# Graph attention: node groups of 2,048 edges in place of supertiles of 1,024

## The edit

Two supertiles become one node group of 2,048 edges (196 groups, a window of 128 nodes each). Both halves share the small node operations, the running maximum, alpha, and one accumulation in PSUM with one merge. The mask is made and subtracted half by half. The leaky maximum is taken before the exponential: ScalarE writes 0.01 times the masked score into `psS`, VectorE takes the larger of this and the score, and one exponential per half follows. The lag between weights and merge is two groups instead of three supertiles, and VectorE scores both halves of group q+2 behind the window of group q. `dbc` and `ubc` keep two buffers of 1,024, now one per half. TensorE no longer has a second accumulator bank.

```diff
-            def step(k, s):
-                t, n, r = RING * k + s, RING * k + (s - RING + LAG + 2), (s + LAG) % 2
-                store_scores(n, r)
-                load_dst(n, r)
-                spread_scores(n, r)
...
+            def pair(turn, i, q, odd, stored, last):
+                for h in range(2):
+                    store_scores(2 * q + h, 2 * odd + h)
+                for h in range(2):
+                    load_dst(2 * q - 2 + h, h)
+                    spread_scores(stored, h, 2 - 2 * odd + h)
...
+                for h in range(2):
+                    sp.wait_ge(v_free[2 * i + h], turn + (1 if i == RING // 2 - 1 else 0))
+                    load_ef(RING * turn + 2 * i + h, 2 * i + h)
```

ScalarE, one window:

```diff
-                    nc.scalar.activation(psS[:, :], dbc[:, s % 2, :], ACT.Square, bias=nbias[:, 0:1], scale=FAR).then_inc(sq_done, 1)
...
-                    nc.scalar.activation(zs[:, :], um[:, :], ACT.Exp, bias=ebias[:, 1:2], scale=SLOPE)
-                    nc.scalar.activation(zb[:, :], um[:, :], ACT.Exp, bias=ebias[:, 0:1]).then_inc(e_done, 1)
+                    nc.scalar.activation(psS[:, :], dbc[:, 0, :], ACT.Square, bias=nbias[:, 0:1], scale=FAR).then_inc(sq_done[0], 1)
+                    act.wait_ge(um_done[0], G)
+                    nc.scalar.activation(psS[:, :], dbc[:, 1, :], ACT.Square, bias=nbias[:, 0:1], scale=FAR).then_inc(sq_done[1], 1)
+                    act.wait_ge(wn1, G)
+                    act.wait_ge(um_done[1], G)
+                    nc.scalar.activation(psS[:, :], um[:, 0:ST], ACT.Identity, bias=wnode[:, 4:5], scale=SLOPE).then_inc(low_done[0], 1)
+                    act.wait_ge(lr_done[0], G)
+                    nc.scalar.activation(psS[:, :], um[:, ST:DT], ACT.Identity, bias=wnode[:, 4:5], scale=SLOPE).then_inc(low_done[1], 1)
...
+                    rescale(G)
+                    weights_out(G, 0)
                     weights_out(G, 1)
+                    for i in range(2):
+                        act.wait_ge(lr_done[i], G)
+                        nc.scalar.activation(e1[:, i * ST:(i + 1) * ST], um[:, i * ST:(i + 1) * ST], ACT.Exp, bias=nn[:, 0:1]).then_inc(e_done[i], 1)
```

VectorE, one window and the scores behind it:

```diff
-                nc.vector.tensor_tensor(e1[:, :], zb[:, :], zs[:, :], ALU.max).then_inc(mx_done, 1)
...
+                    dve.wait_ge(u_in[0], 16 * q + 16)
...
+                    for h in range(2):
+                        dve.wait_ge(low_done[h], G)
+                        nc.vector.scalar_tensor_tensor(um[:, h * ST:(h + 1) * ST], um[:, h * ST:(h + 1) * ST], wnode[:, 3:4], psS[:, :],
+                                                       ALU.add, ALU.max).then_inc(lr_done[h], 1)
                     merge(G)
...
+                for h in range(2 if left >= 3 else 1 if left == 2 else 0):
+                    n = 2 * q + 4 + h
...
+                    score(n, s, turn, y_steps)
+                    dve.wait_ge(u_out[2 * odd + h], 16 * stored)
+                    dve.wait_ge(prod_done, n - 3)
+                    edge_score(2 * odd + h).then_inc(u_done, 1)
```

TensorE, one window:

```diff
+                pe.wait_ge(pt[0], G)
+                pe.wait_ge(merged, G + 1)
+                multiply(0, sv)
+                pe.wait_ge(pt[1], G)
+                multiply(1, sv)
                 if turns:
-                    pe.wait_ge(mx_done, G)
-                    pe.wait_ge(pt[0], G)
-                    turn(0)
...
+                    for i in range(2):
+                        pe.wait_ge(e_done[i], G + 1)
+                        turn(i)
```

More of the change, by code:

```diff
@@ L30 @@
 RING = 10
-LAG = 3
-BEHIND = 2
-AHEAD = 3
+LAG = 2
+AHEAD = 4
 F = 64
@@ L59, in graph_attention @@
     assert 0 < NR <= 4 and OCT >= 4 and OCT % 2 == 0 and E >= ST
-    assert YT * YS == PAIRS and 2 * PAIRS == NB and YS <= RING and YT < TURNS - 1
+    assert YT * YS == PAIRS and 2 * PAIRS == NB and sum(Y_STEPS) == YS and YT < TURNS - 1 and NT % 2 == 1
     chunks = [(b, min(CB, NB - b)) for b in range(0, NB, CB)]
@@ L104, in graph_attention @@
         ubc = sb("ubc", [P, 2, ST])
-        dnone = sb("dnone", [P, ST - PL * J], I32)
+        dnone = sb("dnone", [P, ST], I32)
         trip = sb("trip", [1, TC * P * 2], I32)
[L108 to L111, removed]
+        lowf = sb("lowf", [P, NQ, 2])
+        nidbias = sb("nidbias", [P, NQ])
+        half = sb("half", [P, NQ, 2])
+        keep = sb("keep", [P, NQ, 2])
         low = sb("low", [P, TC, 2])
@@ L157, in graph_attention @@
         u_in = [sem(f"u_in{r}") for r in range(2)]
-        u_out = sem("u_out")
+        u_out = [sem(f"u_out{r}") for r in range(4)]
         idx_in = [sem(f"idx_in{s}") for s in range(RING)]
@@ L276, in _ @@
                 sp.dma_start(wo_xx[i * F:(i + 1) * F, i * F:(i + 1) * F], w_out[0:F, :]).then_inc(w_in, 16)
-            for s in range(3):
+            for s in range(4):
                 load_ef(s, s)
@@ L285, in _ @@
             sp.dma_start(bounds_f.rearrange("(c p) k -> p c k", p=P), bf[:, :, :]).then_inc(bounds_out, 16)
-            for s in range(3, 6):
+            for s in range(4, 6):
                 load_ef(s, s)
@@ L292, in _ @@
+            for n in range(4):
                 store_scores(n, n)
-                spread_scores(n, n)
+            for h in range(2):
+                spread_scores(1, h, h)
             for s in range(6, RING):
                 load_ef(s, s)
[L296 to L299, removed]
-            def step(k, s):
-                t, n, r = RING * k + s, RING * k + (s - RING + LAG + 2), (s + LAG) % 2
-                store_scores(n, r)
-                load_dst(n, r)
-                spread_scores(n, r)
[L306 to L311, removed]
+            def pair(turn, i, q, odd, stored, last):
[4 more added lines that the diff above has]
+                    spread_scores(stored, h, 2 - 2 * odd + h)
+                ahead = (2 * i + AHEAD) % RING
+                if not last or 2 * i + AHEAD < RING:
+                    for h in range(2):
+                        sp.wait_ge(h_in[ahead + h], 16 * J * (turn + (1 if 2 * i + AHEAD >= RING else 0)))
+                        load_src(RING * turn + 2 * i + AHEAD + h, ahead + h)
+                elif 2 * i + AHEAD == RING:
+                    sp.wait_ge(h_in[0], 16 * J * TURNS)
+                    sp.dma_start(srcs[0:PL, 0, :], src[full * ST:E].rearrange("(p j) -> p j", j=J).bitcast(U32)).then_inc(idx_in[0], 16)
+                for h in range(2):
+                    sp.wait_ge(v_free[2 * i + h], turn + (1 if i == RING // 2 - 1 else 0))
+                    load_ef(RING * turn + 2 * i + h, 2 * i + h)
@@ L313, in _ @@
+            for h in range(2):
+                store_scores(4 + h, h)
+            for h in range(2):
+                load_dst(2 + h, h)
+                spread_scores(1, h, 2 + h)
             for s in range(AHEAD):
@@ L315, in _ @@
                 load_src(RING + s, s)
[L316 to L330, removed]
+            with sp.Fori(0, (TURNS - 2) // 2) as kk:
+                for h in range(2):
+                    for i in range(RING // 2):
+                        n = RING // 2 * (1 + h) + i - 2
+                        pair(2 * kk + 1 + h, i, RING * kk + n, n % 2, RING // 2 * kk + (n - 1) // 2 + 1, False)
@@ new lines, in _ @@
+            for k in range(1 + (TURNS - 2) // 2 * 2, TURNS):
+                for i in range(RING // 2):
+                    q = RING // 2 * k + i - 2
+                    pair(k, i, q, q % 2, (q - 1) // 2 + 1, k == TURNS - 1)
+            last_pair = NQ - 1
+            for q in (last_pair - 2, last_pair - 1, last_pair):
+                odd = q % 2
+                for h in range(2 if q < last_pair else 1):
+                    store_scores(2 * q + h, 2 * odd + h)
+                for h in range(2):
+                    load_dst(2 * q - 2 + h, h)
+                    spread_scores((q - 1) // 2 + 1, h, 2 - 2 * odd + h)
+                if q == last_pair - 2:
@@ L370, in _ @@
                 gather(s, P)
[L371 to L383, removed]
+            arrived, freed_last = pool.alloc_register("arrived"), pool.alloc_register("freed_last")
+            with pool.Fori(1, TURNS) as k:
+                pool.reg_mov(arrived, 16 * k + 16)
+                pool.reg_mov(freed_last, k + 1)
+                indices = pool.snap(arrived)
+                for s in range(RING):
+                    freed = k if s < RING - 2 else pool.snap(freed_last)
+                    pool.wait_ge(pool_step, 2)
+                    pool.wait_ge(idx_in[s], indices)
+                    pool.wait_ge(v_free[s], freed)
+                    gather(s, P)
             pool.wait_ge(idx_in[0], 16 * TURNS + 16)
@@ L480, in pass_on, with node_group @@
                 act.reg_add(g, g, 1)
-            def supertile(k, s, ahead):
-                t = RING * k + s
+            def node_group(q, arrived, ahead):
                 act.reg_mov(low_block, act.snap(coming[0]))
@@ L487, in supertile @@
                 windows = act.snap(count, min_val=1, max_val=NB)
[L488 to L491, removed]
```

(174 more changed lines are left out.)

196 lines of the change are left out of this document (87 added, 109 removed).

## What the kernel has to compute

```python
h_src, h_dst = nfeats[src], nfeats[dst]
e = leaky_relu(concat([h_src, h_dst, efeats]) @ W_attn + b_attn, negative_slope=0.01)[:, 0]
m = concat([h_src, efeats]) @ W_ne
ex = exp(e - segment_max(e, dst)[dst])
alpha = ex / segment_sum(ex, dst)[dst]
z = segment_sum(alpha[:, None] * m, dst)
out = relu(concat([nfeats, z]) @ W_out)
x = layernorm(x + out)
```

## Baseline

| what | value |
|---|---|
| profiled execution | 4886.2 us, span 4884.4 us |
| PE, DVE, ACT, POOL busy | 43%, 54%, 47%, 71% of the span |
| gathers (L365) | 3,128, mean 1093 ns, 908.5 us between them by "issue" |
| prod, u (L621, L625) | 391 each, 1226 and 1220 ns |
| max of exponentials (L694) | 392, 1224 ns |
| masked maximum um (L735) | 391, 1221 ns |
| mask psS, exponentials zs, zb on ACT | 391 each, 1117, 1132, 1133 ns |
| granted TensorE clock | 0.652 of full |
| DMA | mean 129 GB/s, 628.94 MB |

### Its profile

The page is one execution under the profiler, slowest core; times in us unless marked ns, Lnnn a source line. Parts: engine busy times, 40 slices in busy tenths (PEclk is TensorE's granted clock), DMA queues, the critical chain, the costliest instruction groups (busy, mean ns, idle before and its releaser), DMA issues.

```text
span 4884.4 us, 64908 instructions
## 1 busy us (share of the span) xinstructions
PE 2095.1 (43%) x10260; PEld 1944.3 (40%) x10261; DVE 2615.5 (54%) x4868; ACT 2272.5 (47%) x4123; POOL 3444.1 (71%) x3149
## 2 busy tenths in 40 slices
PE   0444444443444444344444443434444434344446
PEld 0434444443433334344333443433434434343346
DVE  5555455554555545555555554545555546455556
ACT  0555455544544444444444444544444545444453
POOL 6677777777777777777777777777777777777751
PEclk8666666666666666666666666666666666666666
DMA  5444445554544445445444544544455445454541
GB/s 114 123 131 130 130 130 130 133 138 120 141 130 130 134 127 137 123 135 136 130 130 130 139 132 119 142 130 130 130 130 141 130 120 149 122 135 129 139 120 53
DMA packets 759572, 628.94 MB, mean 129 GB/s; under 512 B 608412, under 2 KB 608796, under 8 KB 759332
## 3 DMA queue, kind: packets, MB, share of 16 engines
q1 hardware_dynamic: 646164, 519.51, 35.8%
q0 software_dynamic: 100096, 102.60, 12.6%
q10 hardware_dynamic: 13072, 4.80, 0.5%
HBM read 621.58 MB, written 4.81 MB: 128 GB/s over the span
## 4 chain that ended last, share of the span: by engine, by line
issue 29%; DVE 21%; another core or an unknown queue 21%; DVEq 14%; ACT 10%; ACTq 4%; PE 1%; POOL 0%
DVE u L625 5%; DVE e L694 5%; DVEq L749 3%; DVE prod L621 3%; ACT psS L498 2%; DVE acc L687 2%; DVEq L716 2%; ACT zs L507 2%; DVEq L687 1%; ACT zb L508 1%; DVE bounds L739 1%; ACTq L512 1%; ACT acc L470 1%; ACT pT L460 1%
## 5 line engine op out<-in xcount | busy, mean ns | idle before, releaser
L365 POOL DMA_INDIRECT V<-in_x_dram,srcs x3128 | 3418.8, 1093 | 1319.5 <-issue 908.5
L855 PE MATMUL psT<-ident,e 128*128 128x128 f32 x3136 | 826.8, 415 | 2730.2 <-DVE e L694 1760.1
L855 PEld LDWEIGHTS psT<-ident,e 128*128 128x128 f32 x3136 | 600.1, 217 | 2876.6 <-DVE e L694 1850.6
L861 PE MATMUL psG<-V,pT 128*128 x6288 | 1360.4, 389 | 0.0
L861 PEld LDWEIGHTS psG<-V,pT 128*128 128x128 f32 x6288 | 1310.1, 306 | 0.0
L460 ACT COPY pT<-psT 128x512 f32<-128x512 f32 x785 | 451.8, 576 | 1344.1 <-remote 1274.2
L621 DVE TENSOR_TENSOR prod<-V,wa 128x1024 f32<-128x1024 f32 x391 | 479.4, 1226 | 532.0 <-issue 532.0
L694 DVE TENSOR_TENSOR e<-zb,zs 128x1024 f32<-128x1024 f32 x392 | 479.9, 1224 | 527.0 <-remote 460.4
L735 DVE CUSTOM_DVE_ANT_0 um<-ubc,psS 128x1024 f32<-128x1024 f32 x391 | 477.3, 1221 | 126.6 <-ACT psS L498 81.0
L625 DVE TENSOR_REDUCE u<-prod 128x8 f32<-128x1024 f32 x391 | 477.0, 1220 | 51.0 <-issue 17.0
L502 ACT ACTIVATE ebias<-wnode,nn 128x3 f32<-128x3 f32 x391 | 115.4, 295 | 718.0 <-DVE nn L741 422.4
(11 more groups left out here) (96 smaller groups left out, 616.9 us busy)
## 6 DMA issues: line engine op xcount, KB each, us to landing
ubc<-scores SPq DMA_DIRECT2D x391, 512.0 KB
dbc<-in_dst_dram SPq DMA_DIRECT2D x390, 512.0 KB
V<-in_edge_attr_dram SPq DMA_DIRECT2D x390, 256.0 KB
V<-in_x_dram,srcs POOLq DMA_INDIRECT x3128
scores<-u SPq DMA_DIRECT2D x391, 4.0 KB
srcs<-in_src_dram SPq DMA_DIRECT2D x390, 4.0 KB
out_dram<-y SPq DMA_DIRECT2D x12, 256.0 KB
xt<-in_x_dram ACTq DMA_DIRECT2D x6, 448.0 KB
```

Source lines behind the costliest of these rows:

```text
L365: nc.gpsimd.indirect_dma_start(V[0:n, s, j, 0:F], None, x[:, :], bass.IndirectOffsetOnAxis(ap=srcs[0:n, s, j:j + 1], axis=0)).then_inc(h_i ...
L855: last = nc.tensor.transpose(psT[:, i, j * P:(j + 1) * P], e1[:, :].rearrange("q (p j) -> q j p", j=J)[:, 4 * i + j, :], ident[:, :])
L861: last = nc.tensor.matmul(psG[:, bass.ds(bk, 1), 0:AW].rearrange("p a f -> p (a f)"), pT[:, i, j * P:(j + 1) * P], V[:, bass.ds(sv, 1), 4 ...
```

## A guess before measuring

Bound: the consumer chain, with refills exposed between groups. 9.5 us to the second maximum plus the remaining steps gave 23.1 us; with 2.3 of stalls, 25.4 us times 196 groups, plus 275 us start and tail: 5,250 us (4,880 to 5,580).

## Measured

Slower: a run takes 10.5% more time than it did.

The changed kernel takes 5406.02 us (5390.94 to 5407.93), the kernel before 4888.45 us in the same comparison: a ratio of 1.1052, interval 1.1037 to 1.1066. It is 10.5% slower.

The account below looks back on a forecast made before the run.

Parts of the forecast that it names:

- The main cause: Between groups: double buffering of dst and scores is lost; four 512 KB transfers at about 295 GB/s queue behind the score store.
- The longer window: Masks and leaky passes alternating through one PSUM tile; a rival from the follow-up experiments (5,300 to 5,410 us), given no chance.
- The refill: From last score to second maximum: first pair of transfers lands some 6 us after the score, second near 9.5 us.
- The stalls: Pauses on the consumer chain, 5.7 us per pair before; fewer instructions and waits hiding some leave perhaps 2.3 us.
- The other argument: On the consumer chain: waits hide some stalls; with fewer instructions, 5.7 us per pair falls to perhaps 2.3.
- The rest of the group: After refill: second maximum 1.22 us, leaky passes 5.0 with handovers, merge 1.0, gap 1.1, two products and two sums 5.3.
- The limit it gave to the other side: GpSimd's gathers set the pace if transfers land early and hide stalls: 21.3 us a group, 4,450 us; faster 0.13.
- The gathers do run shorter: On GpSimd: 16 gathers per pair, 1.093 us plus 0.30 each, 22.3 us; less without the maximum of two exponentials.

## Review

### Why the prediction was right, and where it was off

It forecast 5,250 us (4,880 to 5,580), slower; measured 5406.02, ratio 1.1052.

**The main cause is the one it named.** The two buffers for spread `dst` and scores hold the two halves of one group, so their refill can only start when the group is done, and it was queued behind the scores that VectorE writes last. In the trace 10.51 us of a group's 26.13 pass between the last score and the first masked maximum. Runs that touch only this give it back: releasing the refill before the scores brought 1.1052 down to 1.017, moving ScalarE's wait for the second half of `dst` from the head of the group to its use brought it to 0.9987, and a quarter of the refill's bytes in the same order to 1.021. Put alone into the kernel before, the late refill made that 1.24 times as long (one run). The longer window (masks and leaky passes in turn through one PSUM tile, one accumulator) was the rival, and none of these runs changed it.

**The refill was sized too short.** The prediction put the second maximum 9.5 us after the last score; it starts 13.06 us after (2537.04 against 2523.98). Its model let each half start as it landed, the first pair some 6 us after the score. The first half's scores landed 7.31 us after it (2531.29), and the masks did not start then: ScalarE waits for both halves of `dst` before the first mask, and began at 2532.87. Moving that one wait gave back all that the change had lost; the second maximum then came 9.73 us after the last score in the group looked at, and 10.65 in place of 13.17 at the median of the groups from 1,000 to 4,000 us. The wait stands in the changed kernel's ScalarE program, though not in the cuts of the diff shown here, and the prediction did not reckon with it.

**The stalls were sized too long, and for the wrong reason.** It kept 2.3 us a group of the 5.7 us of pauses of the kernel before, arguing from fewer instructions and from new waits that hide some of them. In the changed kernel's chain no pause of that kind is left (0% against 21%). Instruction count is not why: the kernel before with the late refill has as many instructions as before and 1%. The other argument, a wait in the open, fits better: in both, TensorE's products come when a run of gathers is nearly over (2 and 7% of the gathers overlap a product record, 46% in the kernel before). The rest of the group, from the second maximum to the last score, was forecast as 13.6 us and takes 13.06. So 3.56 too little, 0.54 and 2.3 too much: 25.4 forecast, 26.1 measured. That the two lie so near is in part luck, as errors of opposite sign cancel.

**The limit it gave to the other side was too fast.** The prediction's way to a faster kernel, "GpSimd sets the pace at 21.3 us a group, 4,450 us", supposed that gathers run without a gap. Five kernels land in one place: the kernel before (1), the early release of the refill (1.017), ScalarE's later wait (0.9987), a quarter of the refill's bytes in the changed order (1.021) and with the early release (1.022). With only four of each eight gathers the early release went to 0.8636, so the gathers held that one, at more than their own 19.9 us: in the run with an early quarter refill it is 23.5 us from the first gather of one group to that of the next (2503.94 to 2527.41), of which 3.8 us is GpSimd waiting for TensorE to free a buffer.

That gathers hold the other four too was not tried by halving them, but all five traces share a sign that the rest lack (1,000 to 4,000 us of each). The semaphore signal of a window's last product comes within 0.02 us of the end of its record in the changed kernel, in the kernel before with the late refill and with half the gathers. In the five it comes, at the median, 3.7 us (the kernel before), 4.3 (late quarter), 10.2 (later wait), 11.7 (early release) and 13.6 us (early quarter) behind it. In these five 33 to 46% of the gathers run beside a product of TensorE, in the other three 0 to 7%. A buffer that TensorE frees late stops GpSimd. So this is probably, though not shown, where the expected gain of less work went: the kernel before, with 23.6 us for two supertiles, stood at a limit set by its gathers already (16 of its longer ones take 22.3 us without a wait), so 200 us less of VectorE and 240 us less of ScalarE could buy nothing, and 26.1 us a group is what was over it.

**The gathers do run shorter,** as it said: 946 ns on average against 1093. Before, the long ones (up to 2,018 ns) lay beside VectorE's product of V with the weights and its maximum of the two exponentials, which both read two SBUF tensors: 648 of the 649 gathers over 1.2 us overlap one of the two. The start decides: a gather that began in the first 0.15 us of such an instruction took 2.00 us at the median, one that began 0.7 to 0.9 us into it 1.33, one that began before it 0.95, so what it lost is about the rest of VectorE's instruction. The change drops the second, and it also moves the product's weights to PSUM, which the prediction missed. The Trainium skill, GPSIMD Engine Reference, Specifications, says that GpSimd shares its SBUF interfaces with VectorE and contends with its instructions that have two SBUF inputs; this trace agrees, with those gathers and the 147 ns of the mean. The shorter gathers brought no time in the changed kernel, where GpSimd waits 1300.5 us for buffers.

**What stays open** is why what waits for TensorE resumes only some 3 us after GpSimd's run of gathers has ended, when TensorE's records end 14 us earlier (both in the run with an early quarter refill). Less refill traffic did not change it and half the gathers removed it; no run separated the gathers' transfers from GpSimd's own work. The ends of matmuls in the records are modelled: the Trainium skill, Perfetto Trace Analysis, Tensor Engine Instruction, says that the profiler estimates them from the instruction's size and the SBUF delay. The traces show when TensorE's signals came, and no run here shows whether the products themselves were late or only their signals.

### What to carry to other kernels

When two steps are joined into one, count the buffers in steps of the new size: two buffers that held two steps now hold one, and the transfer that ran a step ahead stands in the open, here for 10.5 of 26.1 us. Look in the queue that issues a refill for what stands ahead of it, and let each half wait for its own data only. And before taking work off engines that are 50% busy, find the limit that they share: here five arrangements ended within 2.3% of each other, and only the run with fewer gathers went under.

### What the hardware showed that was not expected

A kind of pause can vanish from the chain without a gain: the unknown queue took 21% of the chain before, 0 to 2% where the refill stood between groups, whether that kernel took 1.24 times the time before or 0.9987, 14% when the refill was released early and 22% with a quarter of its bytes. With half the gathers, all of the refill and the early release the chain lists none, and only there did the time fall clearly below the kernel before. What it stood for has to be looked for in other rows: here, in signals of TensorE that came, by the medians of five runs, 3.7 to 13.6 us after its own records. As GpSimd itself waits for TensorE's release, a run of 16 gathers (about 20 us at 0.94 us and 0.30 between) costs 23.5 us or more: a wait of 3.8 to 4.6 us, by the medians of the four such runs (early release with all bytes and with a quarter, later wait, late quarter), stands behind a run of gathers.
